# A copy of the high keys and the exponential beside it change places on ScalarE

**Profiler page.** The page is one execution under the profiler, slowest core; times in us unless marked ns, Lnnn a source line. Parts: engine busy times, 40 slices in busy tenths (PEclk is TensorE's granted clock), DMA queues, the critical chain, the costliest instruction groups (busy, mean ns, idle before and its releaser), DMA issues.

```text
span 1209.1 us, 26329 instructions
## 1 busy us (share of the span) xinstructions
PE 1157.8 (96%) x8794; PEld 952.2 (79%) x8794; DVE 946.5 (78%) x1611; ACT 871.3 (72%) x1891; POOL 758.3 (63%) x1064
## 2 busy tenths in 40 slices
PE   6999999999999999999999999999998789899998
PEld 4778888888888888888888888888877558588886
DVE  4777777887788778787777888778877769499997
ACT  5577777777777777777777777777777647378885
POOL 7987887888788888888888888887873000000000
PEclk9999999999999999999999999999999879999999
DMA  7135776557765668755677656676554999479990
GB/s 257 38 85 153 203 192 164 159 161 200 193 177 171 159 176 216 189 158 149 179 204 193 165 162 168 188 203 171 167 142 102 281 393 392 159 250 364 367 362 22
DMA packets 129327, 236.72 MB, mean 196 GB/s; under 512 B 15014, under 2 KB 42150, under 8 KB 128812
## 3 DMA queue, kind: packets, MB, share of 16 engines
q1 hardware_dynamic: 129196, 235.05, 65.4%
HBM read 140.87 MB, written 17.04 MB: 131 GB/s over the span
## 4 chain that ended last, share of the span: by engine, by line
PE 69%; SPq 13%; DMA 5%; POOL 5%; DVE 4%; issue 3%; ACT 2%; ACTq 0%; POOLq 0%; DVEq 0%
PE ps L1571 25%; PE ps L1435 14%; SPq L354 11%; PE ps L1597 5%; DMA k_stack<-kt_hi 5%; PE ps L1630 5%; PE ps L1798 3%; PE ps L1801 3%; PE ps L1804 3%; PE ps L1819 1%; PE ps L1827 1%; DVE small L1195 1%; PE ps L1823 1%; PE ps L1775 1%; POOL cx_blocks L621 1%
## 5 line engine op out<-in xcount | busy, mean ns | idle before, releaser
L1571 PE MATMUL ps<-w_text,cx_blocks 128*128 128x512 f32 x1974 | 488.4, 394 | 0.5 <-ACT v_first L812 0.5
L1571 PEld LDWEIGHTS ps<-w_text,cx_blocks 128*128 128x128 f32 x1974 | 366.9, 188 | 86.8 <-issue 9.4
L855 ACT ACTIVATE p<-ps,small 128x512 f32<-128x512 f32 (+2 forms) x400 | 272.4, 683 | 85.4 <-DVE small L1197 80.2
L1195 DVE TENSOR_REDUCE small<-ps 128x1 f32<-128x512 f32 (+2 forms) x400 | 269.5, 674 | 62.8 <-PE ps L1597 61.9
L1435 PE MATMUL ps<-ident,p 128*128 128x128 f32 x1584 | 213.4, 274 | 24.6 <-ACT p L855 14.4
L1435 PEld LDWEIGHTS ps<-ident,p 128*128 128x128 f32 x1584 | 184.8, 141 | 59.0 <-ACT p L855 22.2
L837 ACT ACTIVATE pt<-ps 128x512 f32<-128x512 f32 (+1 forms) x296 | 164.5, 592 | 22.0 <-PE ps L1435 21.9
L621 POOL TENSOR_TENSOR cx_blocks<-cx_sum,small 128x256 fp32r<-128x256 f32 x188 | 122.7, 653 | 58.5 <-PE ps L1571 46.8
L1197 DVE TENSOR_TENSOR small<-small 128x1 f32<-128x1 f32 x400 | 139.3, 348 | 13.7
L623 POOL TENSOR_TENSOR cx_blocks<-cx_sum,cx_blocks 128x256 fp32r<-128x256 f32 x188 | 140.4, 747 | 14.8
L1597 PE MATMUL ps<-k_stack,q_stack 96*128 96x512 f32 (+1 forms) x400 | 145.6, 440 | 0.0
(11 more groups left out here) (252 smaller groups left out, 1964.1 us busy)
## 6 DMA issues: line engine op xcount, KB each, us to landing
expert<-experts SPq DMA_DIRECT2D x34, 1536.0 KB, 8.9
k_stack<-kt_hi SPq DMA_DIRECT2D x384, 128.0 KB, 3.0
cx<-ctx_t SPq DMA_DIRECT2D x48, 512.0 KB, 4.5
k_stack<-kt_lo SPq DMA_DIRECT2D x192, 128.0 KB, 2.9
codes<-codes SPq DMA_DIRECT2D x64, 256.0 KB, 4.5
code_scale<-code_scales SPq DMA_DIRECT2D x64, 256.0 KB, 4.8
scaled<-codes SPq DMA_DIRECT2D x64, 256.0 KB, 4.4
weight_q<-scaled SPq DMA_DIRECT2D x1, 4096.0 KB, 14.1
```

Source lines behind the costliest of these rows:

```text
L855: eng.activation(pb[:, lo:hi], score_bank(s, h)[:, lo:hi], exp, bias=nm[1 - par][:, h:h + 1], accum_out=ls[1 - par][:, h:h + 1]).then_inc( ...
L1195: eng.tensor_reduce(ngm[:, h:h + 1], score_bank(s, h)[:, lo:hi], AX.X, ALU.max, negate=True).then_inc(e_gm, 1)
L1571: last = eng.matmul(ps_a[(p + i + 1) % 2][:, :], blk[:, i, a, c * P:(c + 1) * P], w_t[:, i, w, c * D:(c + 1) * D], start=(i in FRESH and c ...
```

**Starting point.**

- median of 3 runs: 1210.06 us (1205.07 to 1210.54)
- the profiled execution: 1210.86 us
- its span, first to last instruction: 1209.1 us
- mean granted TensorE clock: 0.987
- busy share of TensorE: 96%
- busy share of VectorE: 78%
- busy share of ScalarE: 72%
- busy share of GpSimd: 63%
- SyncE's DMA queue, share of 16 engines: 65.4%

**Task.**

```python
q = rms_norm(linear(x, q_w, q_b), norm_q_w).reshape(B, L, NH, HD)
k = rms_norm(linear(ctx_txt, k_w, k_b), norm_k_w).reshape(B, -1, NH, HD)
v = linear(ctx_txt, v_w, v_b).reshape(B, -1, NH, HD)
...
img_x = attention(q, k_img, v_img)
txt_x = attention(q, k, v)
out = (txt_x + img_x).reshape(B, L, DIM)
return linear(out, o_w, o_b)
```

**Change tried.** In slot 2 (`KT_AT[0]`), `stacked_last` and the first `keys_high` stand behind the exponential of the slot's first head, head 4, and ahead of the copy of product 3. In slots 3, 4 and 5 `keys_high` stays where it was, and nothing changes on the other engines. The slot exists in steps 1 to 24, so 24 instructions change places. `keys_high(s, 0, 1)` is the same call as before, since `KT_AT.index(2)` is 0.

```diff
@@ -888,12 +888,13 @@
                         store_attention()
                     if cur and j in (0, 4):
                         square_keys(s, SQUARE_AT[j], 1)
-                    if cur and j in KT_AT:
-                        if j == KT_AT[0]:
-                            stacked_last()
+                    if cur and j in KT_AT[1:]:
                         keys_high(s, KT_AT.index(j), 1)
                     if score:
                         exponential(2 * j)
+                    if cur and j == KT_AT[0]:
+                        stacked_last()
+                        keys_high(s, 0, 1)
                     if more and kk == 2:
                         store_product(p, 3)
                     if score:
```

**Effect.** Run time stayed within half a per cent, down by 0.49%.

The changed kernel takes 1201.14 us in the median of 19 runs (1196.75 to 1209.26), the kernel before 1207.7 (19 runs, 1202.11 to 1213.03, with the three known ahead). The ratio is 0.9951, 95% interval 0.9935 to 0.9968: 5.9 us faster (3.9 to 7.9), where 8.0 was forecast. The profiled execution has a span of 1196.3 us.

A forecast was written before the change was run, and what follows sets the result against it. TensorE, 96% busy, was taken as the bound, losing time in slot 3 to an exponential held behind stacking DMAs on ScalarE. Gains of 6.7 + 0.6 + 0.6, say 8.0 us, gave 1202 us; range 1197.5 to 1209 (8 in 10).

The forecast's parts named there:

- The place and the exchange of waits: Slot 2 into 3: head 4's probability transposes on TensorE no longer wait for its exponential; key transposes wait for low keys.
- T: Start of L766, ScalarE's copy of the high keys, in slot 2; forecast to stay where the stacking DMA puts it.
- The price of the new wait: Slot 3: after L1081, the low keys, starts, key transposes follow 0.82 us later and products 1.76 us later.
- the other way of the sum: Taking L1081's profiled end as TensorE's release would give 0.56 us per step and some 10.3 us in all.
- The 0.10 us of the scores: Slot 3: two scores take 0.81 us instead of 0.71, the second waiting for head 5's exponential; this wait goes.
- The sum: Steps 2 to 24: gains of 6.7, 0.6 and 0.6 us, 7.9 in all, taken as 8.0 us.
- How many steps give the full 0.42: Of 23 slots in steps 2 to 24, sixteen stalled ones give 0.42 us each, 6.7 us.
- Cost nothing elsewhere: ScalarE's moved exponential, 0.66 us, fits in the 2.80 us of idle time; other waits only come forward.
- No net gain: Rival, 16%: the step's last low keys don't come earlier, the next stall grows by 0.42 us; time 1210.
- Slower: Rival, 6%: behind the exponential the high-key copy becomes late, 0.3 us in each of 24 steps; 7 us, 1217.
- The whole stall goes: Rival, 5%: stacking lands earlier relative to TensorE and all delays vanish; 19 us, 1191.
- the signs I named: Profile after: some 15 low-key rows, head 4's exponential 1 to 2 us before L766, L766's idle time 0.7 shorter.

The follow-up runs named there:

- even_steps: The changed kernel with the new order in even steps only and the old order in odd ones; one run of 1203.07 us.
- behind_both: Stacking waits and high-key copy put behind both exponentials (heads 4 and 5) in ScalarE's slot 2; 1207.0 us, ratio 0.9997 to the kernel before.
- the short kernels: Both orders with each stacking's third part left out, 8 of 24 DMAs; old order 1189.03 us (ratio 0.9833), new order 1188.5 us (0.9829).

**Why the prediction was right, point by point.**

**The place and the exchange of waits.** Right. T stays with the landing in stalled steps, the exponential starts 0.03 us after its maximum in the step shown, p(4) is free, and TensorE waits for the low keys instead. One step in each profile after is an exception, see the rivals.

**The price of the new wait.** Forecast T+1.45 and T+2.39, measured T+1.47 and T+2.40. From the start of the low keys to the key transposes it is 0.84 us (435.85 to 436.69); the single row before had 0.82. Taking the profiled end as the moment of release, as the other way of the sum did, would have been 0.15 us a step too good. The 0.10 us of the scores came back too: 0.71 in the row. The gain of a stalled step, forecast 0.42, is 0.41 in even_steps.

**The sum.** It was 8.0 and came out at 5.9, with 3.9 to 7.9 as the interval; the profiles point at two terms. That the median of 1201.14 is within 1 us of the forecast 1202 is partly luck: the gain was 2.1 us smaller, and the kernel before 2.4 us faster in 19 runs than in the three known ahead. *How many steps give the full 0.42* was mis-sized: forecast 7.9 us. With the landings of each profile fixed (T less the start of p(3)), the old order has products at T+2.81 at the earliest (T+2.99 in the masked step) and the new one at T+2.40. Summed over the 23 steps, the difference of the two delays is 7.8, 6.7 and 7.4 us on the landings of the three profiles before, and 7.5 and 7.2 on the two after: 7.3 in the mean. The profile that I had is the one with the most: 17 of its steps have a delay of 0.42 us or more, in the two others 14 and 16. On the landings of the first profile after, the old order would have had a sum of 15.8 us and not 19.1, so 3.3 us of the fall to 8.4 are luck of the transfers.

*Cost nothing elsewhere* was too good. The loop less the delays of steps 3 to 24 is 800.0, 800.7 and 802.8 us before and 801.8 and 803.5 after, some 1.5 us more. Most of it lies in slot 5: 116.0, 116.0 and 116.2 us before, 117.7 and 116.9 after. A row of idle time there, in one step after:

```profile
113.24 0.66 PE L1436 MATMUL ps<-ident,kb 128*128 128x128 f32 x4 [0.52 <-ACT kb L761]
```

TensorE, now earlier, meets ScalarE's scaling of the fourth tile, which waits for GpSimd's norm. It happens in two steps of the one profile and one of the other. For the loop as a whole the spread of the three profiles before is as large as the difference, but in slot 5 it is 0.2 us against a difference of 1.2. Two profiles after are few, and even_steps, with half of the change, has 116.0 there; so the 1.5 us is likely, not shown. 7.3 less 1.5 is 5.8, beside the measured 5.9 and 5.4.

**The rivals.** *No net gain* did not come: the last low keys of a step end 15.1, 15.0 and 15.2 us after T in the mean of the three profiles before, 14.8 and 14.9 in the two after, and from there to the next T it is 21.9, 22.1 and 22.0 before, 21.8 and 22.0 after, so they move with TensorE and the transfers don't change. *Slower*, the late copy, shows clearly in one step of each profile after, step 22: VectorE's L1198 took 0.63 and 0.68 us instead of 0.16, the exponential began late, and L766 started 0.28 us later than the landing would have let it, with delays of 0.23 and 0.32 us. It isn't more with one exponential in front, but behind_both shows it with two, at the size of the whole gain. *The whole stall goes* needs an earlier landing, as the short kernels show, and then the change is worth nothing.

**Of the signs I named,** three were off. The profile has 8 rows for the low keys in one execution and 13 in the other (10 of them in slot 3), not some 15. L855 of head 4 starts 0.7 to 3.5 us before L766, and 1 to 2 us in only 18 of 46 steps. And the idle time in the row of L766 shrinks by more than the 0.7 I gave: it counts from the end of the exponential, which itself waits 0.90 for the maximum in the step shown. SyncE's time from first to last stacking DMA did stay, at 17.9, 17.9 and 17.9 us before and 17.9 and 17.8 after.

**What to carry to other kernels.**

When an instruction waits for a transfer, everything behind it in its stream waits too. Move ahead of it what is ready, but count what waits for the delayed instruction itself: the gain is the distance between the old wait and the next one, here 0.41 of 1.07 us, and each further wait stands only some tenths behind. And where a stream does several short jobs for different engines, a transfer that comes later holds up all of them: the codes moved on SyncE held up the key norms behind them on GpSimd, and cost 10%.

**What the runs showed that I had not expected.**

The span of one and the same kernel at nearly the same sum of delays (19.1, 20.5, 19.5 us) was 1209.1, 1202.9 and 1204.3 us. The mean granted clock was 0.987, 0.996 and 0.993; in the loop it was 1.00 in all three, and the loop is even the shortest in the first. The difference lies in the parts around it, 390.7, 382.0 and 382.2 us; from 960 to 1186 us the granted clock was 0.95, 0.98 and 0.99.
